# Graph layer on one core: the raw masks in 2 MB transfers into two buffers, in place of 1 MB into four

**Profiler page.** One profiled execution on the slowest core, in us unless ns is written; L12 is line 12 of the kernel. 1 busy time (PEld: TensorE's weight loads), 2 busy tenths in 40 slices (PEclk: granted clock), 3 DMA queues, 4 the chain that ended last, 5 costly groups with the idle time before them and its releaser, 6 DMA issues.

```text
span 289.8 us, 4017 instructions
## 1 busy us (share of the span) xinstructions
PE 275.2 (95%) x1500; PEld 165.2 (57%) x1500; DVE 228.2 (79%) x403; ACT 178.7 (62%) x151; POOL 61.5 (21%) x163
## 2 busy tenths in 40 slices
PE   8899879999998999999999999999999999999990
PEld 8676537767766695444444444444444444478870
DVE  2725777767684959779978979997889999799896
ACT  2557596779739775577656776565875577585110
POOL 1476648658200020000011000100100000200000
PEclk9999979999999999999999999999999999999996
DMA  7994043142442599899999999999999999992122
GB/s 273 425 414 196 0 145 105 43 145 93 199 145 60 232 330 380 319 406 415 423 403 367 403 424 393 395 399 390 336 421 425 414 393 404 413 374 115 70 76 74
DMA packets 14404, 82.86 MB, mean 286 GB/s; under 512 B 1776, under 2 KB 2288, under 8 KB 6192
## 3 DMA queue, kind: packets, MB, share of 16 engines
q1 hardware_dynamic: 11520, 72.88, 64.2%
q0 software_dynamic: 2576, 8.67, 7.8%
q10 hardware_dynamic: 288, 1.05, 0.9%
HBM read 78.38 MB, written 4.21 MB: 285 GB/s over the span
## 4 chain that ended last, share of the span: by engine, by line
PE 62%; DVE 11%; ACT 10%; POOL 10%; issue 4%; DMA 2%; DVEq 0%; ACTq 0%; POOLq 0%
PE bank L753 56%; PE bank L732 4%; ACT mask L384 3%; ACT xs L353 2%; DVE moments L440 2%; DMA xs<-x_nat 2%; POOL newton_b L300 2%; ACT ops L368 2%; ACT xs L373 2%; POOL guess L293 2%; PE bank L708 1%; DVE h_t L473 1%; ACT parts L362 1%; POOL newton_a L297 1%; POOL newton_a L303 1%
## 5 line engine op out<-in xcount | busy, mean ns | idle before, releaser
L753 PE MATMUL bank<-mask,ops 128*128 128x512 f16 (+1 forms) x896 | 170.5, 352 | 0.0
L384 ACT ACTIVATE mask<-raw,steep_bias 128x2048 f16<-128x2048 int32 x64 | 125.4, 1997 | 46.0 <-PE bank L753 37.3
L753 PEld LDWEIGHTS bank<-mask,ops 128*128 128x128 f16 x896 | 87.4, 98 | 81.7 <-issue 0.6
L708 PE MATMUL bank<-h_t,w_all 128*128 128x512 f32 x64 | 31.2, 631 | 3.9 <-ACT parts L362 3.9
L494 DVE TENSOR_TENSOR mask<-mask 128x1024 f16<-128x1024 f16 x32 | 22.0, 688 | 15.0 <-ACT mask L384 15.0
L699 PE MATMUL bank<-w_all,h_t 128*128 128x256 f32 x128 | 29.2, 381 | 0.9 <-DVE h_t L473 0.6
L353 ACT ACTIVATE xs<-xs,shift,rstd 128x256 f32<-128x256 f32 x32 | 16.6, 589 | 17.9 <-POOL shift L308 15.9
L699 PEld LDWEIGHTS bank<-w_all,h_t 128*128 128x128 f32 x128 | 23.8, 190 | 6.0 <-DVE h_t L473 2.2
L732 PE MATMUL bank<-mask,ops 128*128 128x256 f16 x224 | 25.4, 273 | 0.0
L488 DVE TENSOR_TENSOR ops<-parts,ops 128x1792 f16<-128x1792 f32 x8 | 16.2, 2028 | 11.4 <-ACT ops L368 11.2
L732 PEld LDWEIGHTS bank<-mask,ops 128*128 128x128 f16 x224 | 21.9, 98 | 5.2 <-issue 2.9
(11 more groups left out here) (106 smaller groups left out, 197.3 us busy)
## 6 DMA issues: line engine op xcount, KB each, us to landing
raw<-adj_t SPq DMA_DIRECT2D x64, 1024.0 KB, 8.0
xs<-x_nat SPq DMA_DIRECT2D x8, 512.0 KB, 10.0
parts<-x_t POOLq DMA_DIRECT2D x3, 1024.0 KB, 8.7
out<-parts POOLq DMA_DIRECT2D x8, 256.0 KB, 6.9
h_t<-rd_dram POOLq DMA_DIRECT2D x3, 512.0 KB, 8.0
out<-parts SPq DMA_DIRECT2D x4, 256.0 KB, 2.1
mask<-w_own ACTq DMA_DIRECT2D x1, 515.0 KB, 7.5
mask<-w_near ACTq DMA_DIRECT2D x1, 512.0 KB, 5.1
```

What stands on the lines that cost most here:

```text
L384: nc.scalar.activation(mask[:, u % RING, A11:A22 + 1, s * COLS:(s + 1) * COLS], raw[:, step % RAWS, :].rearrange("p (q n) -> p q n", q=4), ...
L708: last = nc.tensor.matmul(s_bank(g, half)[:, :], ws[:, c, half * P:(half + 1) * P], h_t[:, g % 2, c, :], start=(c == 0), stop=(c == KC - 1))
L753: last = nc.tensor.matmul(product_out(b, p), ops[:, o, t, part, :], mask[:, u % RING, slot, left:left + WIDTHS[b]], start=(t == 0 and part ...
```

**Starting point.**

| what | value |
|---|---|
| time, median of 3 runs | 292.53 us (291.87 to 292.64) |
| the profiled execution | 291.64 us, span 289.8 us |
| TensorE busy | 275.2 us (95%) |
| VectorE busy | 228.2 us (79%) |
| ScalarE busy | 178.7 us (62%) |
| conversion (line 384) | 64 instructions, 125.4 us busy, 1997 ns each |
| idle before a conversion, ended by TensorE line 753 | 37.3 us |
| idle before a conversion, ended by the raw DMA | 5.5 us, 6 times |
| DMA moved | 82.86 MB, mean 286 GB/s |
| raw transfers | 64 of 1024 KB, median 8.0 us from issue to landing |

**Task.**

```python
h = jnp.maximum(_layernorm(x, axis=-1), 0.0)
mask = (adj > 0).astype(x.dtype)
deg = jnp.sum(mask, axis=1, keepdims=True)
agg = mask @ h / jnp.maximum(deg, 1.0)
self_f = h @ W_self + b_self
nb_f = agg @ W_nb + b_nb
out = jnp.concatenate([self_f, nb_f], axis=-1) @ W_comb + b_comb
return x + jax.nn.relu(out)
```

**Modification.** The two halves of a unit are laid side by side in each partition's row in device memory, and one transfer brings the whole unit. The raw ring has two buffers of a whole unit (32 KB a partition in all, as before). The load of unit u waits until both steps of unit u-2 are converted. The conversions stay at half a unit each. In the issue order at the start, the second raw load stands behind both x groups 4 and 5.

```diff
-RAWS = 4
+RAWS = 2
...
-        raw = sb("raw", [P, RAWS, 4 * COLS], I32)
+        raw = sb("raw", [P, RAWS, 8 * COLS], I32)
...
-            def load_raw(step):
-                if step >= RAWS:
-                    sp.wait_ge(converted, step - RAWS + 1)
-                sp.dma_start(raw[:, step % RAWS, :], adj_t[step]).then_inc(raw_landed[step % RAWS], 16)
+            def load_raw(u):
+                if u >= RAWS:
+                    sp.wait_ge(converted, 2 * (u - RAWS) + 2)
+                sp.dma_start(raw[:, u % RAWS, :], adj_t[u]).then_inc(raw_landed[u % RAWS], 16)
 
             for g in range(4):
                 load_x(g)
             load_raw(0)
             load_x(4)
+            load_x(5)
             load_raw(1)
-            load_x(5)
-            load_raw(2)
             load_x(6)
-            load_raw(3)
             load_x(7)
-            for step in range(RAWS, 2 * UNITS):
-                load_raw(step)
+            for u in range(RAWS, UNITS):
+                load_raw(u)
...
             def convert(step):
                 u, s = step // 2, step % 2
-                act.wait_ge(raw_landed[step % RAWS], 16 * (step // RAWS + 1))
+                act.wait_ge(raw_landed[u % RAWS], 16 * (u // RAWS + 1))
...
-                                     raw[:, step % RAWS, :].rearrange("p (q n) -> p q n", q=4), ACT.Sigmoid,
+                                     raw[:, u % RAWS, s * 4 * COLS:(s + 1) * 4 * COLS].rearrange("p (q n) -> p q n", q=4),
+                                     ACT.Sigmoid,
                                      bias=steep_bias[:], scale=2 * STEEP).then_inc(converted, 1)
...
-        steps.append(part.reshape(-1, P, 4 * COLS))
+        steps.append(part.reshape(-1, 2, P, 4 * COLS).transpose(0, 2, 1, 3).reshape(-1, P, 8 * COLS))
```

**After the run.** Change in run time: +4.0%.

The kernel after took 303.58 us (302.96 to 305.72) against 292.49 us, a ratio of 1.040 (95% interval 1.037 to 1.044): 11 us slower. Ratios in this document leave out disturbed executions, so that a median beside one can differ a little from it.

The account below looks back on a forecast made before the run. The prediction took TensorE's matmuls to bound the kernel from 110 us on, at 6.04 us a unit. With the 11.2 us buffer round inside 12.08 us, the change summed to zero on the path: 292.6 us, range 291.5 to 295.6.

Parts of the forecast that it names:

- most likely no change: Whole kernel: predicted chance 0.60 of a time within 0.3%, against 0.08 faster and 0.32 slower.
- TensorE is the bound from 110 us on, and bytes and instructions stay the same: From 110 us: 224 matmuls nearly without gaps, 6.04 us a unit; bytes, conversions, matmuls unchanged, half the raw issues gone.
- A buffer's round is 7.3 us of transfer and 3.9 us of conversion, 11.2 us for two units, with 0.9 us to spare: Raw buffers: 2 MB landing plus conversion pair, claimed to fit within TensorE's 12.08 us for two units.
- The other traffic: Beside the masks' 347 GB/s: 58 GB/s of stores and x reloads, claimed to delay some landings by more than the spare.
- The ring of three masks takes up the delays, with about 6 us of slack: Mask buffers: conversion starts 12.08 us before its matmuls, needs 3.9 us plus some 2 us of sums.
- The tightest place is at 124 to 128 us: Conversions already waited for DMA there; unit 8 whole at 126.4 us, summed by 132.4, against matmuls at 134.3.
- The way to a slower time: the round over 12.08 us until the mask ring is used up: Idle gaps between 2 MB transfers, with stores and x reloads, stall TensorE some 4 us, giving 296.5 us; slower 0.32.
- 405 GB/s: Raw transfers: rate used to price another 1 MB at 2.6 us, on top of 4.7 us, the best 1 MB landing.

**Why the prediction was wrong.**

The prediction said 292.6 us (291.5 to 295.6) and most likely no change. It was 303.58 us. The main cause: a whole-unit buffer must wait for its second half to land before the first half can be converted, and for its second half to be converted before the first half can be reloaded. With only two such buffers the raw masks come every 6.52 us a unit on average, where TensorE takes 6.04 us (eight units in 48.37 us). Those two waits put into the old kernel with its 64 transfers of 1 MB gave 310.41 us, 1.054 (1.048 to 1.060) times the kernel before, beside 307.50 us, 1.050 (1.045 to 1.055), for the changed kernel on the same chip.

- *TensorE is the bound from 110 us on, and bytes and instructions stay the same.* Right for before, and conversions, matmuls and megabytes did stay the same. But an unchanged amount of work says nothing about when its data comes.
- *A buffer's round is 7.3 us of transfer and 3.9 us of conversion, 11.2 us for two units, with 0.9 us to spare.* This step failed: the landing was sized too small, and the spare was not there. The 7.3 us were made from the shortest landing of 1 MB, 4.7 us, which belongs to the first part of the kernel, where nothing else was in flight. They were nearly right for that case: the 2 MB transfers took 7.6 us at best. In the part that counts they took 8.6 us at the median:

```profile
DMA to landing us min/median/max: 7.7/8.6/11.3
```

This is the view of the raw transfers of the kernel after from 110 to 260 us. The round is 8.6 + 3.9 = 12.5 us at the median, over TensorE's 12.08, and the measured pace of 6.52 us makes 13.0 us of it on average. The other traffic, for which the prediction saw 58 GB/s and whose delays it left to the mask buffers, had to be in the round from the start. Two stretches of the changed kernel show it, with four 2 MB loads each. The loads issued from 154 to 174 us ran beside a reload of x and the degree broadcast, those from 182 to 200 us beside stores of a finished block alone:

```profile
DMA to landing us min/median/max: 8.7/10.0/10.9
...
DMA to landing us min/median/max: 7.8/8.0/8.2
```

With 3.9 us of conversion the round is 13.9 us in the first stretch and 11.9 us in the second, where TensorE takes 12.08 us: the stream fell behind while x was reloaded and the degrees were broadcast, and just kept TensorE's pace after it. What the next 2 MB load, in flight at the same time for a part of each landing, adds to it was not measured by itself.

The Trainium skill (DMA: Bandwidth & Descriptors, section "Anatomy of one DMA — SWDGE (gpsimd) path") fits one transfer as about 2.0 us plus its bytes at 436 GB/s, for transfers issued by GpSimd; an estimate by it is 4.4 us for 1 MB and 6.8 us for 2 MB. The transfers here were issued by SyncE, and with nothing else in flight the trace shows 4.7 and 7.6 us, so both are longer, and by more for 2 MB; the measurement decides, and under load it is 8.6 us.

- *The ring of three masks takes up the delays, with about 6 us of slack.* Wrong in kind. A ring of buffers lends its slack once and gets it back only while the raw stream is faster than TensorE. Here it was slower by 0.48 us a unit on average, or 12 us over the 25 units from unit 6 to 31, and the last conversion started 11.8 us later than in the kernel before. The loss came with each reload of x and degree broadcast (6.96 us a unit from 155.95 to 183.78 us and again from 208.19 to 229.08 us), and in between the stream went at 6.10 us a unit, so that nothing was regained. VectorE made it worse: in the part where it finishes a block it needs about 6.17 us a unit without a pause (its sums started at 183.31, 189.48 and 195.65 us), so that time lost there stays lost.
- *The tightest place is at 124 to 128 us.* TensorE had not lost anything there; its first stop was at 184 us, when the slack had been used up.
- *The way to a slower time: the round over 12.08 us until the mask ring is used up.* This was named, and it is the mechanism that happened. Its price of about 4 us was too low, since it counted one stall, where the disturbance came back with every block and the stream had no spare in between.

What the profile of the kernel before did show, and the prediction did not use: a half's buffer had a round of 8.0 us landing + 2.0 us conversion, about 10.0 of 12.08 us, and ScalarE idled 2.15 us before a unit. That is the spare of the old arrangement. And in the stretch that gave the prediction its 405 GB/s the DMA engines were busy for 0.99 of the time, so that a landing with nothing else in flight was not to be expected there. The change adds 2.0 us to the first half's round (the other half's conversion), and on top of that the wait for the other half to land. Each of the two additions, tried alone, already used up the spare: reloading both halves only after the whole unit's conversion gave 297.79 us, 1.016 (1.011 to 1.022) times the kernel before, and converting only after both halves had landed 299.80 us, 1.022 (1.017 to 1.028).

The strongest other explanation was that the 16 KB pieces hold up the small degree transfers, and through them VectorE, which waited 5.2 us for the degree broadcast in the changed kernel. With 8 KB pieces that wait was 0.7 us, and the time 309.33 us. With VectorE's finishing moved one unit later the only such wait left ended at 289 us, long after TensorE's first stops, and the time was 309.94 us. The kernel before, timed beside them, took 292.34 us. In the changed kernel the broadcast did hold VectorE until 181.1 us, just ahead of TensorE's first stop. But the unit that TensorE then wanted was converted only at 181.80 us, and VectorE began its sums at 183.31 us, 1.5 us later; for the next two units the same difference is 1.8 us. By these times the broadcast made at most about 1.8 of the 5.0 us lost up to 206.4 us, an estimate. It has a part in the loss, but is not its main cause.

**What to carry to other kernels.**

The same bytes of buffer in fewer, larger pieces are less buffering: a piece is held from its first byte's request to its last byte's use, so add up the whole round (landing under the load of that stretch, wait for the piece to be complete, use of all of it) and compare it with the consumer's time for as many pieces as there are buffers. Take the landing time from the loaded stretch, not the shortest one. A ring further on covers single delays; against a pace that is a few per cent too slow, or delays that come back before the slack is regained, it only puts off the first stall.

**What the runs showed of the hardware that was not expected.**

- The kernels that wait for the raw DMA vary more than the kernel before: the kernel after took 303.58 and 307.50 us (medians) at two times, with 292.49 and 292.53 us for the kernel before beside it, and the executions of the kernel with both waits lay between 306.82 and 313.87 us, those of the kernel before beside it between 292.32 and 293.21 us. Whether the chip makes the difference was not tried.
- A store of 4 KB of degrees, with raw transfers in flight, took 5.9 us to land before and 11.0 us after (medians of three stores). With 8 KB pieces in the transfers of 2 MB it was 8.0 us, and with both waits and 1 MB transfers 6.7 us; but with either wait alone, also at 1 MB, it was 11.2 and 10.8 us. The size of the pieces does not explain it by itself; what does is open.
